# First-block endings of a two-block kernel: the moments, the first gate, the second batch's rows and six weight splits move one block earlier

### Which function is being tuned?

```python
x = x + xattn0(layernorm(x), ctx)      # linear attention over 32 batches, 128 rows each
x = x + ffn0(layernorm(x))             # below
x = x + xattn1(layernorm(x), ctx)      # 32 heads of 32, h @ Wq with Wq 1024 x 1024
x = x + layernorm(x) @ sign * softplus(scale)

def ffn0(h):
    query = h @ Wq.T
    scores = (query @ Wr.T) @ (aux_keys @ Wr.T).T / sqrt(48) + log_rel
    # top 8 of 256 slots, softmax, sum of their values, @ Wvd.T @ Wvu.T -> aux_out
    log_var = log1p(var(h))
    norm_var = log_var / (mean(log_var) + 1e-6)      # mean over the rows of all 32 batches
    u = clip(norm_var * 0.5 + sigmoid(gelu(h @ Wu1.T + bu1) @ Wu2.T + bu2) * 2.5, 0, 5)
    gate = sigmoid(gate_w1 * clip((u - 0.5) / 1.5, 0, 1) + gate_bias)
    return h + where(gate < 0.05, 0, gate) * aux_out
```

### Which lines change?

Into the drain of block a_ go: the row moments (with their matmul into a free column of a bank, and with the logarithm made before the table for tanh is loaded), the first batch's uncertainty and gate, the second batch's load of x1, its `make_h`, its transposes and the high and low parts of them, and the splits of six of the eight query weight tiles. The last two stay at the end of the first turn of block b_, and the matmuls wait for all eight at once. The raw weights are loaded in the drain, to where the low parts and further scratch lie; `WQ_ORDER` is the order of the splits that this needs. The second batch's sum goes to `x2[1]`, and GpSimd's sum for it no longer waits for the first batch's result. All positions in `AT` are new, those of the 32 batches' work too.

```diff
--- before.py
+++ after.py
@@ -112,32 +112,39 @@
 AT = {
...
-    "row_scale": -144, "norm_q": 74, "add_x": 310, "low_q": 107, "low_xn": -36, "low_ctx": -279, "low_mix": 182,
-    "mix_heads": 268, "make_k3": -11, "add_to_c": 127, "make_k1": -71, "make_k0": -110, "make_k2": -53, "make_q": 93,
-    "sum_squares0": 333, "sum_squares1": 363, "make_vo": 8, "turn_first": 367, "up_first": 369,
-    "log_norm0": 163, "log_norm1": 172, "invert_norm0": 167, "invert_norm1": 182, "exp_k1": -257, "high_ctx": -390,
...
+    "row_scale": -118, "norm_q": 77, "add_x": 313, "low_q": 123, "low_xn": -7, "low_ctx": -214, "low_mix": 185,
+    "mix_heads": 282, "make_k3": 1, "add_to_c": 141, "make_k1": -56, "make_k0": -101, "make_k2": -30, "make_q": 104,
+    "sum_squares0": 350, "sum_squares1": 373, "make_vo": 21, "turn_first": 356, "up_first": 374,
+    "log_norm0": 168, "log_norm1": 195, "invert_norm0": 183, "invert_norm1": 203, "exp_k1": -240, "high_ctx": -348,
+    "load_second_x": -76, "load_heads_wq": -164, "load_heads_wq_end": -64, "turn_second": 383, "sum_moments": 377,
+    "make_second_h": 209, "high_second": 218, "log_moments": 206, "tanh_first_learned": 216, "tanh_first_gate": 217,
+    "low_second": 365, "var_moments": 358, "mean_moments": 360, "uncertain_first": 362, "gate_first": 363,
+    "high_heads_wq0": 182, "low_heads_wq0": 317, "high_heads_wq1": 191, "low_heads_wq1": 333, "high_heads_wq2": 201,
+    "low_heads_wq2": 359, "high_heads_wq3": 208, "low_heads_wq3": 360, "high_heads_wq4": 210, "low_heads_wq4": 361,
+    "high_heads_wq5": 215, "low_heads_wq5": 364,
 }
+
+WQ_ORDER = 5, 4, 3, 2, 6, 7, 0, 1
...
+    def sum_tile(self, i):
+        return self.x2[1] if i.index == 1 else self.xh
...
     def up_and_query(i):
 
         need(pe, f.hT_low, i, 2)
+        need(pe, f.x2_made, i.before(1), 1)
...
-        need(pool, f.x2_made, i.before(1), 1)
+        if i.index != 1:
+            need(pool, f.x2_made, i.before(1), 1)
-        nc.gpsimd.tensor_tensor(f.xh[:, :], f.x1[i.odd][:, :], f.h[:, :], ALU.add).then_inc(f.xh_added.sem, 1)
+        nc.gpsimd.tensor_tensor(f.sum_tile(i)[:, :], f.x1[i.odd][:, :], f.h[:, :], ALU.add).then_inc(f.xh_added.sem, 1)
...
+        xn_raw1 = beneath("xn_hl1_raw", [P, DM])
+        xn_lo1 = sb("xn_hl1_lo", [P, DM], F32R)
+        (x1_second,) = f.beneath(("x1_o", [P, DM], F32))
+        xn_hl += [(sb("xn_hl1_hi", [P, DM], F32R), xn_lo1, xn_raw1)]
         f.row = f.row0, f.row1
-        f.x1, f.h, f.xh = [x_sb[2]], o_sb[0], xn_hl[1][2]
+        f.x1, f.h, f.xh = [x_sb[2], x1_second], o_sb[0], xn_hl[1][2]
+        f.rows = rows
...
+            def load_second_x():
+
+                done(sp, q_ready, KT * LAST + KT - 1)
+                landed(sp, x1_stored, 1)
+                sp.dma_start(f.x1[1][:, :], x1_dram[1]).then_inc(f.x1_in.sems[1], 16)
+
+            def load_heads_wq():
+
+                done(sp, out_made, 2 * LAST + 1)
+                for n in (4, 5, 2, 3, 0, 1):
+                    sp.dma_start(f.wq_raw[:, n], w["L1_xattn_Wq"][n * P:(n + 1) * P, :]).then_inc(f.raw_loaded[n // 2], 16)
+
+            def load_heads_wq_end():
+
+                done(sp, sq_summed, 2 * LAST + 1)
+                done(sp, x1_kept, LAST)
+                for n in (6, 7):
+                    sp.dma_start(f.wq_raw[:, n], w["L1_xattn_Wq"][n * P:(n + 1) * P, :]).then_inc(f.raw_loaded[n // 2], 16)
+
...
+            def turn_second():
+
+                need(pe, f.h_made, second, 1)
+                done(pe, o_scaled, 2 * LAST + 1)
+                for t in range(KT):
+                    mm = nc.tensor.transpose(o_bank[t // 4][:, (t % 4) * P:(t % 4 + 1) * P], f.h[:, t * P:(t + 1) * P], ident[:, :])
+                    if t % 4 == 3:
+                        mm.then_inc(f.h_turned.sem, 1)
+
+            def sum_moments():
+                pe.wait_ge(moments_logged, 1)
+                done(pe, c_copied, LAST)
+                nc.tensor.matmul(c_bank[:, HALF - 1:HALF], ones[:, :].bitcast(F32), log_sum, start=True,
+                                 stop=True).then_inc(moments_summed, 1)
...
+            def make_second_h():
+                make_h(second)
+
+            def high_second():
+                need(act, f.uq_ready, first, 1)
+                for half in range(2):
+                    need(act, f.h_turned, second, half + 1)
+                    nc.scalar.copy(f.hT[0][:, 4 * half:4 * half + 4].rearrange("p t c -> p (t c)"),
+                                   o_bank[half][:, :]).then_inc(f.hT_high.sem, 1)
+
+            def log_moments():
+                act.wait_ge(moments_step, 3)
+                nc.scalar.activation(log_var, var_n, ACT.Ln, bias=1.0, accum_out=log_sum).then_inc(moments_logged, 1)
+
+            def tanh_first_learned():
+                tanh_learned(first)
+
+            def tanh_first_gate():
+                tanh_gate(first)
+
+            def high_heads_wq(n):
+                tile = WQ_ORDER[n]
+                act.wait_ge(f.raw_loaded[tile // 2], 16 * 2)
+                if tile < 5:
+                    act.wait_ge(slot_made, 3)
+                nc.scalar.copy(f.wq_hi[:, tile], f.wq_raw[:, tile]).then_inc(f.wq_high, 1)
...
+                for r in range(2):
+                    nc.vector.tensor_copy(f.row[r][:, 0:2].unsqueeze(1), rows[:, r:r + 1, 0:2]).then_inc(f.row_taken.sem, 1)
...
+            def low_second():
+                for half in range(2):
+                    part = slice(4 * half, 4 * half + 4)
+                    need(dve, f.hT_high, second, half + 1)
+                    nc.vector.tensor_tensor(f.hT[1][:, part].rearrange("p t c -> p (t c)"), o_bank[half][:, :],
+                                            f.hT[0][:, part].rearrange("p t c -> p (t c)").bitcast(F32),
+                                            ALU.subtract).then_inc(f.hT_low.sem, 1)
+
+            def var_moments():
+                done(dve, x1_kept, LAST)
+                nc.vector.tensor_scalar(var_eps, keep[:, :, 1], EPS, None, ALU.add).then_inc(moments_step, 1)
+                dve.wait_ge(moments_step, 1)
+                nc.vector.reciprocal(inv_var, var_eps).then_inc(moments_step, 1)
+                dve.wait_ge(moments_step, 2)
+                nc.vector.tensor_tensor(var_n, keep[:, :, 1], inv_var, ALU.mult).then_inc(moments_step, 1)
+
+            def mean_moments():
+                dve.wait_ge(moments_summed, 1)
+                nc.vector.tensor_scalar(mean_n, c_bank[:, HALF - 1:HALF], 1.0 / (B * P), 1e-6, ALU.mult,
+                                        ALU.add).then_inc(moments_step, 1)
+                dve.wait_ge(moments_step, 4)
+                nc.vector.reciprocal(inv_mean, mean_n).then_inc(moments_step, 1)
+                dve.wait_ge(moments_step, 5)
+                nc.vector.tensor_scalar(rows[:, :, 2], log_var[:, 0:OWN], inv_mean, 0.5, ALU.mult,
+                                        ALU.mult).then_inc(moments_step, 1)
+
+            def uncertain_first():
+                dve.wait_ge(moments_step, 6)
+                uncertainty(first)
+
+            def gate_first():
+                gates(first)
+
+            def low_heads_wq(n):
+                tile = WQ_ORDER[n]
+                dve.wait_ge(f.wq_high, n + 1)
+                nc.vector.tensor_tensor(f.wq_lo[:, tile], f.wq_raw[:, tile], f.wq_hi[:, tile].bitcast(F32),
+                                        ALU.subtract).then_inc(f.wq_low, 1)
...
-def row_moments(nc, sb, sem, total, ones, keep, rows):
...
-    def on_act(act):
-        nc.scalar.preload_act_table_set(LN_EXP)
-        act.wait_ge(s_dve, 3)
-        nc.scalar.activation(log_var[:, :], var_n[:, :], ACT.Ln, bias=1.0, accum_out=log_sum[:, :]).then_inc(s_act, 1)
-        nc.scalar.preload_act_table_set(EXP_TANH)
-
-    def on_pe(pe):
-        pe.wait_ge(s_act, 1)
-        pe.wait_ge(s_pool, 1)
-        nc.tensor.matmul(total, ones[:, :], log_sum[:, :], start=True, stop=True).then_inc(s_pe, 1)
-
...
             def start(eng, i):
-                load_x1(i.after())
-                load_wq()
                 load_kv(i)
                 load_kv(i.after())
...
-            moments_pool(pool)
...
-                    pool.wait_ge(s_wq_low, KT)
...
-                if i.index == 0 and half == 0:
-                    pe.wait_ge(s_wq_low, KT // 2 * (part + 1))
+                if i.index == 0 and half == 0 and part == 0:
+                    pe.wait_ge(s_wq_low, KT)
...
-                    if first is not None and s == STEPS - 1:
+                    if first is not None and first.index > 1 and s == STEPS - 1:
                         turn_h(first)
...
-                    if ffn is not None and ffn.index == 0:
-                        if s == 0:
-                            tanh_learned(ffn)
-                            make_h(first)
-                        elif s == 1:
-                            tanh_gate(ffn)
-                        elif s == 2:
-                            high_h(first)
...
```

(88 more changed lines are left out.)

127 lines of the change are left out of this document (39 added, 88 removed), and 10 rows, old and new, of the table AT.

### What did one profiled run look like?

How to read it: one execution, slowest core, us unless ns; L and a number is a source line. 1 busy time by engine, 2 the same in 40 slices (tenths; PEclk the granted TensorE clock), 3 DMA queues, 4 the chain that set the end, 5 groups by cost and what they waited for, 6 DMA issues and landing times. The chain is left out here.

```text
span 1304.1 us, 18450 instructions; the slowest of 8 cores (1293.2 to 1304.1 us)
## 1 busy us (share of the span) xinstructions
PE 1222.9 (94%) x5802; PEld 898.4 (69%) x5802; DVE 1118.4 (86%) x1547; ACT 1051.1 (81%) x1867; POOL 946.5 (73%) x737
## 2 busy tenths in 40 slices
PE   4899999999999999999999999999979489987898
PEld 3577677777777777777777777777658366665687
DVE  4999999999999999999999999999865577868512
ACT  4699899999999999999999999999974457777411
POOL 3489899999899999999899999998982133225210
PEclk8999999999999999999999999999988699998899
DMA  5754867655554545654545565554630510027301
GB/s 147 161 129 114 186 149 163 135 130 128 121 122 114 144 120 135 138 127 114 129 114 129 131 135 132 133 118 113 153 109 25 189 46 17 25 86 261 113 25 41
DMA packets 166756, 156.50 MB, mean 120 GB/s; under 512 B 11906, under 2 KB 145860, under 8 KB 165380
## 3 DMA queue, kind: packets, MB, share of 16 engines
q1 hardware_dynamic: 166660, 155.33, 48.0%
HBM read 78.74 MB, written 9.44 MB: 68 GB/s over the span
## 5 line engine op out<-in xcount | busy, mean ns | idle before, releaser
L684 POOL TENSOR_TENSOR a_q_T_lo<-a_q_T_raw,a_q_T_hi 128x512 fp32r<-128x512 f32 x256 | 330.1, 1296 | 28.3 <-ACT a_q_T_raw L987 28.3
L676 POOL TENSOR_TENSOR a_q_sm<-a_q_sm,a_q_inv 128x1024 f32<-128x1024 f32 x128 | 244.4, 1909 | 56.7 <-DVE a_q_inv L1169 56.7
L762 PE MATMUL a_qT_and_c<-a_k_expT,a_ctxT 128*128 128x512 f32 x512 | 264.3, 598 | 1.7 <-issue 1.7
L770 PEld LDWEIGHTS a_qT_and_c<-a_ident,a_q_sm 128*128 128x128 f32 x1024 | 124.4, 140 | 109.4 <-issue 94.0
L986 ACT CAST a_q_T_hi<-a_qT_and_c 128x512 fp32r<-128x512 f32 x256 | 153.4, 599 | 30.3 <-PE a_qT_and_c L770 30.1
L1140 DVE TENSOR_REDUCE a_k_neg<-a_k_bank 128x1 f32<-128x1024 f32 x126 | 153.0, 1214 | 18.9 <-PE a_k_bank L97 18.8
L977 ACT ACTIVATE a_q_sm<-a_q_sm 128x1024 f32<-128x1024 f32 x128 | 136.6, 1067 | 31.3 <-DVE a_q_sm L1157 31.2
L770 PE MATMUL a_qT_and_c<-a_ident,a_q_sm 128*128 128x128 f32 x1024 | 153.7, 273 | 6.8 <-ACT a_q_T_raw L987 5.7
L1151 DVE TENSOR_REDUCE a_q_neg<-a_q_wide 128x16 f32<-128x1024 f32 x128 | 153.5, 1199 | 7.6 <-PE a_q_wide L97 4.9
L987 ACT COPY a_q_T_raw<-a_qT_and_c 128x512 f32<-128x512 f32 x256 | 157.0, 613 | 0.0
L1157 DVE TENSOR_TENSOR a_q_sm<-a_q_wide,a_q_neg 128x1024 f32<-128x1024 f32 x128 | 154.0, 1203 | 2.8 <-PE a_qT_and_c L770 1.3
(11 more groups left out here) (290 smaller groups left out, 2891.9 us busy)
## 6 DMA issues: line engine op xcount, KB each, us to landing
a_k_expT<-a_k_blocks SPq DMA_DIRECT2D x512, 128.0 KB, 3.2
a_ctx_raw<-in_ctx_dram SPq DMA_DIRECT2D x32, 512.0 KB, 4.4
a_x<-in_x_dram SPq DMA_DIRECT2D x32, 512.0 KB, 3.6
a_ctxT<-in_ctx_T_dram SPq DMA_DIRECT2D x32, 512.0 KB, 3.3
b_wq_raw<-in_L_xattn_Wq_dram SPq DMA_DIRECT2D x8, 512.0 KB, 9.5
wo_raw<-in_L_xattn_Wo_dram SPq DMA_DIRECT2D x4, 1024.0 KB, 11.5
sign_raw<-in_L_ffn_sign_dram SPq DMA_DIRECT2D x4, 1024.0 KB, 14.1
x_scratch<-a_o SPq DMA_DIRECT2D x4, 512.0 KB, 7.2
```

The source lines that it names most:

```text
L676: nc.gpsimd.tensor_tensor(sm, sm, q_inv[n % 2][:, :].unsqueeze(2).to_broadcast([P, 2 * H0, D0]), ALU.mult).then_inc(q_normed, 1)
L684: nc.gpsimd.tensor_tensor(lo, raw, hi.bitcast(F32), ALU.subtract).then_inc(q_low, 1)
L762: nc.tensor.matmul(c_bank[:, :], ctxT[i % 2][:, m], k_expT[i % 2][:, m], start=(m == 0), stop=(m == KT - 1)).then_inc(c_step, 1)
L770: mm = nc.tensor.transpose(qT_bank[:, t * P:(t + 1) * P], q_sm[s // 2 % NPAIR][:, at:at + P], ident[:, :])
```

### How long did it take before?

| what | before |
|---|---|
| median of 3 runs (lowest, highest) | 1305.88 us (1304.69, 1311.52) |
| profiled execution: its own time | 1305.88 us |
| profiled execution: span of core 4, the slowest | 1304.1 us |
| spans of the 8 cores | 1293.2 to 1304.1 us |
| busy share of the span: PE, DVE, ACT, POOL | 94%, 86%, 81%, 73% |
| PE busy in the first 900 us, granted clock | 876.4 us, 0.99 |
| PE busy in 1020 to 1030 us, granted clock | 3.05 us, 0.68 |
| PE busy in 1030 to 1040 us, granted clock | 1.94 us, 0.50 |
| PE busy in 1050 to 1060 us, granted clock | 10.00 us, 1.00 |

### What was expected?

It took TensorE to bound the kernel nearly everywhere except behind block b_'s start, where it waits; -15 - 1 + 3 gave about -12 or -13 us, so 1293.5 us, between 1286 and 1303.

### Did it help?

Run time went down by 1.3%.

Over ten executions each, the changed kernel takes 1287.82 us (median) and the kernel before 1304.91 us: 17.1 us less. The ratio of the undisturbed executions is 0.9869, 95% interval [0.9836, 0.9901], so it is faster by 1.0 to 1.6%. In the profiled execution (1286.48 us) core 0 is the slowest, with a span of 1284.7 us.

The account below looks back on a forecast made before the run.

Parts of the forecast that it names:

- The product can start some 2 us into the block: about 15 us less.: Start of block b_: second batch's first product, about 17 us behind the start, comes some 2 us in; about 15 us less.
- What it waits for is a chain on the path: moments, gate, sum, transposes.: Start of block b_: TensorE waits for moments with two table loads, gate, first batch's sum, second batch's transposes and split.
- Eight splits shrink to two, so they don't end last.: Start of block b_: eight weight splits, 9.3 us of VectorE and 7.9 of ScalarE, shrink to two and don't end last.
- TensorE regains in clock about 1 us more.: TensorE's granted clock, 0.52 just behind the start of block b_: what it regains is worth about 1 us more.
- The drain pays 2 to 3 us.: Drain before block b_: moved casts and gate steps stand in order in the first batch's chain; costs 2 to 3 us.
- All positions are new; I take that as nothing, give or take 4 us.: The 32 batches' table: all positions new, nearly the same order on TensorE; taken as nothing, give or take 4 us.

### Why was the prediction right, and which steps missed?

The measured 1287.82 us lies in the range, and the change is faster, as forecast; the gain is 17.1 us where about 12.4 were forecast (1293.5 us), over a third more. The step that failed is the one that took the new order of the pieces as nothing; the account of what TensorE waited for was incomplete besides.

**The main cause.** Everything that block b_ needed first was made or loaded behind its start, and TensorE stood still for it: the first query product came 25.1 us into the block, and comes at 10.4 us after the change (medians over the eight cores). These 14.7 us are three quarters of the 19.3 us by which the span of the median core fell. No single one of the moved things carries them. Put back one at a time into the changed kernel, the moments and the gate move that product by 5.4 us (the kernel takes 1294.56 us), the six weight splits by 2.9 (1289.18 us), the second batch's rows by 2.3 (1290.24 us); gate and splits put back together move it by 8.3, to 18.6 (1293.67 us). The 6.5 us that are missing to 25.1 go to what is left of the old start: the second batch's rows and the loads of the weights' 4 MB and of the second x1, which were issued there and whose data ScalarE awaited, in order, ahead of the gate. The loads alone were not put back, so how the 6.5 us divide is not measured. That work other than the gate ended nearly as late is seen from the other side: in the kernel before, the gate taken ahead of everything that waits for a load brought the first batch's sum from 11.5 to 5.6 us into the block, and the time stayed (ratio 0.9995, interval 0.9981 to 1.0008). In the trace of that kernel (core 5) the first cast still starts only 7.3 us into the block, and the last two wait for their weights until 15.3 us.

**"The product can start some 2 us into the block: about 15 us less."** Right. It starts at 1.7 us instead of 16.6, and the query product moves by 14.7.

**"What it waits for is a chain on the path: moments, gate, sum, transposes."** Right as a list of what ended last, incomplete as a cause. The chain of moments and gate alone needs 5.8 us to the sum, with everything else in place; the other half of the old 11.5 us was ScalarE, in order, waiting for x1 and weights between the two tanh of the gate: with the second tanh moved ahead of these waits, the sum came at 5.6 us. The Trainium skill, page "ScalarE: Activation LUTs", section "What ACT_TABLE_LOAD costs", has a table load at about 1283 ns, and the trace agrees, with 1.28 us for each of the two. The same section puts a whole switch at 2.66 us with a drain; here the next activation starts 1.29 us after the load does, so the measurement decides for the shorter one.

**"Eight splits shrink to two, so they don't end last."** Right for the two that are left, with the query product at 10.4 us. With all eight in the block they end last by 2.9 us, and the kernel takes 1.4 us more (1289.18 us): moving them is worth less than their 2.9 us, as in the drain they cost 1.8 (67.2 against 65.4 us on the median core).

**"TensorE regains in clock about 1 us more."** Not seen. The second batch's 24 first products, from the first to the end of the last, take 6.0 us before and 6.2 us after on the median core, and from the first query product to the first load of the next block it is 164.9 before and 164.3 us after. The higher mean clock of the block's start (0.91 against 0.52) goes with the earlier start of the work and is no gain beside it.

**"The drain pays 2 to 3 us."** Right in size on the median core. With the new order and none of the moved work block b_ starts at 1014.7 us, with the moved work at 1017.0: 2.3 us. But the cores differ: from the last of the 32 batches' 128x1024 subtractions to block b_ they take 63.6 to 65.0 us without the moved work and 66.2 to 72.3 with it. The cause named, a cast that waits for its load in order ahead of other work of the drain, is seen best with the moments and the gate put back: there one cast waits 1.1 to 5.5 us, and this stretch grows with it from 66.3 to 73.4 us.

**"All positions are new; I take that as nothing, give or take 4 us."** This step failed. The new order alone, in the kernel before, brings the start of block b_ from 1020.4 to 1014.7 us: 5.7 us, outside the 4 us allowed. The prediction compared the order of the 32 batches' pieces and rightly found nothing there (the last of them starts at 950.0 and 950.5 us). It says nothing of the order of the drain's own pieces, which the same table sets. Before, TensorE's granted clock falls a second time in the drain on seven of the eight cores: it is 0.51 to 0.68 from 980 to 990 us (its lower level, 1.2 GHz, would be 0.50), and 32 products of the slot values take 6.0 to 6.8 us. On the eighth core it is 1.00 there, the same products take 3.68 us, and the drain (from that last subtraction to block b_) takes 65.5 us instead of 69.5 to 71.1. With the new order the clock is 1.00 there on all eight cores, the products take 3.79 us, and the drain 63.6 to 65.0 us. So some 5 of the 5.7 us are clock and about 1 is tighter packing. What makes the clock fall on seven cores and not on the eighth is not shown.

The sum, set right: -5.7 for the order, +2.3 for the moved work, -14.7 at the start of block b_, -0.6 from there to block c_: 18.7 us of the 19.3 us of the median core, and 17.1 us between the medians of the timed executions. Without the order's 5.7 us the gain would have been 11.4 to 13.6 us, near the 12.4 us forecast: the terms of -15 and +3 came out within 1 us, the 1 us for the clock was not seen, and the term taken as nothing carried the error. That the time still lies in the range, near its lower end of 1286 us, is owed to the width of the range and not to this step.

### What carries over to other kernels?

Where a block starts with several chains and loads of about the same length, taking one away can show nothing (here 1305.08 against 1305.55 us) where taking all is worth 14.7 us: price them as a group, by what ends last once all are gone, and look for in-order engines in which a short step stands behind one that waits for a load. When a table of positions is new as a whole, compare the order of the pieces that run once as well as that of the steady part; here it was worth 5.7 us. And a drain with gaps can be paid twice, since TensorE's granted clock may fall in it: here a second fall cost about 5 us on seven of eight cores, and none with an order that kept TensorE busier. Read it on every core, as the one without the fall shows its price.

### What did the runs show of the hardware that had not been expected?

A VectorE step of 128x256 that takes 0.29 us by itself (the kernel after, core 0, at 1000.65 us) takes several microseconds while GpSimd fills a large tile with zeros, and ends just after the fill does. The kernel after, core 0, VectorE then GpSimd:

```profile
1032.26 2.70 DVE L336 TENSOR_SCALAR b_zt<-b_zt 128x256 f32<-128x256 f32 x1
...
1031.29 3.52 POOL L1591 MEMSET b_k_diag_lo<- 128x4096 f32 x1
```

It ends at 1034.96, the fill at 1034.81 us. With the gate ahead in the kernel before, the same step took 4.71 us, from 1036.91 to 1041.62, under a fill that ended at 1041.47. On core 0 after the change the `TENSOR_TENSOR` of the same size just ahead, under the same fill, took 0.42 us. The Trainium skill, page "SBUF — State Buffer", section "Who interferes with whom", says that `tensor_scalar` can run in a two-port mode that takes the port pair shared with GpSimd as an exclusive lock, while a `tensor_tensor` with both inputs in SBUF is held by a GpSimd instruction that reads SBUF and not by one that only writes. The trace agrees as to the lock, and as to the fill, which only writes and leaves the `TENSOR_TENSOR` alone. It costs nothing here: on core 0 TensorE shows no wait from 1032 to 1048 us.
